# Half-chunk weight pieces stored one after another in memory, and VectorE's first addition of a pair moved ahead of the third quantising

### What is the reference?

```python
def ternary_quant(w):                      # W_up, W_gate: [8192, 2048]; W_down: [2048, 8192]
    scale = jnp.mean(jnp.abs(w)) + EPS     # one scale for the whole matrix
    return jnp.clip(jnp.round(w / scale), -1.0, 1.0) * scale
...
x = layernorm(x + attn(x))                 # low rank: [.., 2048] -> 64 -> 256 -> 64 -> 2048
up   = jnp.einsum('bsd,ed->bse', x, ternary_quant(W_up))
gate = jnp.einsum('bsd,ed->bse', x, ternary_quant(W_gate))
hidden = silu(up) * gate
return layernorm(x + jnp.einsum('bse,de->bsd', hidden, ternary_quant(W_down)))
```

### What does the change do?

In memory each 1 MB chunk is now two pieces of 512 KB, one after the other, where before a piece was every second 4 KB of the chunk. A load of a piece therefore reads one contiguous 512 KB; it still writes 4 KB to each of 128 partitions. In the first stage a chunk that is only summed is read with 8 KB to a partition as before (two neighbouring rows of a piece), and the chunks that stay are read as two pieces. In the loop over groups `add_22` and `gate_22` come ahead of the quantising of the next group's B22. The host code lays the weights out to match.

```diff
-    wu_in = nc.dram_tensor("w_up", [EC, 128, CH], F32, kind="ExternalInput").ap()
+    wu_in = nc.dram_tensor("w_up", [EC, 2, 128, PC], F32, kind="ExternalInput").ap()
...
     def half_of(n, h):
-        return (wu_in, wg_in, wd_in)[n // 64][n % 64][:, PC * h:PC * (h + 1)]
+        return (wu_in, wg_in, wd_in)[n // 64][n % 64, h]
...
-                if i < EC - 1:
-                    e.dma_start(out=slot[i % 8][:], in_=wu_in[sum_chunk(i)]).then_inc(d_w[i % 8], 16)
+                if i < EC - RES:
+                    e.dma_start(out=slot[i % 8][:], in_=wu_in[sum_chunk(i)]
+                                .rearrange("h (q r) x -> (h q) (r x)", r=2)).then_inc(d_w[i % 8], 16)
+                elif i < EC - 1:
+                    e.dma_start(out=slot[i % 8][:].rearrange("p (h x) -> p h x", h=2),
+                                in_=wu_in[sum_chunk(i)].rearrange("h p x -> p h x")).then_inc(d_w[i % 8], 16)
             for q in range(4):
                 e.dma_start(out=slot[7][:, 512 * q:512 * (q + 1)],
-                            in_=wu_in[7][:, 512 * q:512 * (q + 1)]).then_inc(d_l[q], 16)
+                            in_=wu_in[7, q // 2][:, 512 * (q % 2):512 * (q % 2 + 1)]).then_inc(d_l[q], 16)
...
                 gate_11(g)
+                add_22(g)
+                gate_22(g)
                 quant(g + 1, B22)
-                add_22(g)
                 t2(g + 1)
-                gate_22(g)
                 t3(g + 1)
                 add_12(g)
                 quant(g + 1, B21)
```

More of the change, by code:

```diff
@@ L33, in build_core @@
     dvec_in = nc.dram_tensor("d_vec", [1, D], F32, kind="ExternalInput").ap()
-    wu_in = nc.dram_tensor("w_up", [EC, 128, CH], F32, kind="ExternalInput").ap()
-    wg_in = nc.dram_tensor("w_gate", [EC, 128, CH], F32, kind="ExternalInput").ap()
-    wd_in = nc.dram_tensor("w_down", [EC, 128, CH], F32, kind="ExternalInput").ap()
+    wu_in = nc.dram_tensor("w_up", [EC, 2, 128, PC], F32, kind="ExternalInput").ap()
+    wg_in = nc.dram_tensor("w_gate", [EC, 2, 128, PC], F32, kind="ExternalInput").ap()
+    wd_in = nc.dram_tensor("w_down", [EC, 2, 128, PC], F32, kind="ExternalInput").ap()
     out = nc.dram_tensor("out", [T, D], F32, kind="ExternalOutput").ap()
@@ L1020, in by_hidden @@
     def by_hidden(w):
-        return np.ascontiguousarray(np.asarray(w, np.float32).reshape(EC, 128, DC, 128)
-                                    .transpose(0, 3, 2, 1).reshape(EC, 128, CH))
-    wd = np.ascontiguousarray(np.asarray(L0_ffn_W_down, np.float32).reshape(4, 512, 16, 4, 128)
-                              .transpose(0, 2, 4, 3, 1).reshape(EC, 128, CH))
+        return np.ascontiguousarray(np.asarray(w, np.float32).reshape(EC, 128, 2, 8, 128)
+                                    .transpose(0, 2, 4, 3, 1).reshape(EC, 2, 128, PC))
+    wd = np.ascontiguousarray(np.asarray(L0_ffn_W_down, np.float32).reshape(4, 512, 16, 2, 2, 128)
+                              .transpose(0, 2, 3, 5, 4, 1).reshape(EC, 2, 128, PC))
     nc = build_core()
```

### What did one profiled run look like?

The page is one execution under the profiler, slowest core; times in us unless marked ns, Lnnn a source line. Parts: engine busy times, 40 slices in busy tenths (PEclk is TensorE's granted clock), DMA queues, the critical chain, the costliest instruction groups (busy, mean ns, idle before and its releaser), DMA issues.

```text
span 1741.2 us, 20376 instructions; the slowest of 8 cores (1695.5 to 1741.2 us)
## 1 busy us (share of the span) xinstructions
PE 1383.5 (79%) x6113; PEld 615.2 (35%) x6113; DVE 943.9 (54%) x1548; ACT 638.1 (37%) x1042; POOL 41.6 (2%) x41
## 2 busy tenths in 40 slices
PE   6433149675999999887776877877899999999997
PEld 3322014232434343333332323332344444444443
DVE  2656546334566566466565655766563353443545
ACT  2655436353666665433333333333411100000104
POOL 1321000000000000000000000000000000000000
PEclk9666569887999999899888898999899999999999
DMA  9999988999999999688888797888866664444655
GB/s 298 334 334 337 334 252 228 247 261 267 297 320 324 317 324 299 200 242 231 253 236 225 233 268 230 238 251 258 258 188 205 205 193 154 161 145 151 209 172 207
DMA packets 107549, 430.45 MB, mean 247 GB/s; under 512 B 11553, under 2 KB 11553, under 8 KB 96305
## 3 DMA queue, kind: packets, MB, share of 16 engines
q1 hardware_dynamic: 70256, 293.11, 53.5%
q10 hardware_dynamic: 37186, 136.04, 27.1%
HBM read 412.33 MB, written 16.78 MB: 246 GB/s over the span
## 4 chain that ended last, share of the span: by engine, by line
DMA 43%; PE 42%; ACT 7%; DVE 4%; issue 3%; ACTq 1%; DVEq 0%; SPq 0%
PE pb L483 24%; DMA sts<-w_down 19%; PE pb L443 15%; DMA stq<-w_up 12%; DMA slot<-w_up 5%; ACT sts L589 4%; DMA slot<-u 3%; DVE blk L802 2%; DMA slot<-w_gate 1%; ACT ost L665 1%; DMA sts<-w_gate 1%; DMA dv_s<-d_vec 1%; PE ps_u L390 1%; DMA z_scr<-slot 0%; ACTq L581 0%
## 5 line engine op out<-in xcount | busy, mean ns | idle before, releaser
L443 PE MATMUL pb<-xs,blk 128*128 128x512 f16 x2048 | 506.9, 403 | 137.8 <-ACT pb L633 100.2
L802 DVE TENSOR_SCALAR blk<-stq,hc 128x1024 int16<-128x1024 f32 x360 | 269.7, 749 | 387.9 <-PE pb L483 210.8
L443 PE MATMUL pb<-x,blk 128*128 128x512 f16 x1536 | 371.9, 394 | 59.4 <-DVE pb L865 58.2
L483 PE MATMUL pb<-blk,hid 128*128 128x512 bf16 x1920 | 414.6, 379 | 0.0
L443 PEld LDWEIGHTS pb<-xs,blk 128*128 128x128 bf16 x2048 | 204.0, 102 | 427.8 <-issue 227.9
L589 ACT ACTIVATE sts<-sts 128x1024 f32<-128x1024 f32 x178 | 188.3, 1058 | 253.3 <-DMA sts<-w_down 244.5
L483 PEld LDWEIGHTS pb<-blk,hid 128*128 128x128 bf16 x1920 | 187.8, 98 | 226.7 <-issue 0.4
L443 PEld LDWEIGHTS pb<-x,blk 128*128 128x128 bf16 x1536 | 153.5, 101 | 261.2 <-issue 97.2
L805 DVE TENSOR_SCALAR blk<-blk 128x1024 bf16<-128x1024 int16 x376 | 160.6, 427 | 40.6 <-DVE blk L802 0.9
L655 ACT ACTIVATE z<-z,nmr,rstd 128x512 f32<-128x512 f32 x32 | 23.0, 801 | 348.5 <-DMA z<-z_scr 348.5
L609 ACT ACTIVATE hid<-pb,hc 128x512 bf16<-128x512 f32 x128 | 85.4, 686 | 136.6 <-DVE pb L865 97.0
(11 more groups left out here) (100 smaller groups left out, 630.6 us busy)
## 6 DMA issues: line engine op xcount, KB each, us to landing
stq<-w_gate SPq DMA_DIRECT2D x128, 512.0 KB, 7.1
sts<-w_down ACTq DMA_DIRECT2D x128, 512.0 KB, 6.6
stq<-w_down SPq DMA_DIRECT2D x128, 512.0 KB, 4.7
slot<-w_up SPq DMA_DIRECT2D x63, 1024.0 KB, 23.0
stq<-w_up SPq DMA_DIRECT2D x112, 512.0 KB, 8.8
slot<-w_gate ACTq DMA_DIRECT2D x78, 512.0 KB, 9.5
sts<-w_gate ACTq DMA_DIRECT2D x50, 512.0 KB, 9.3
slot<-u SPq DMA_DIRECT2D x8, 1024.0 KB, 28.5
```

The lines of the kernel that those rows point to most:

```text
L443: mm = e.matmul(bank[:], w[:, 128 * c:128 * (c + 1)], x[:, HALF * c:HALF * (c + 1)], start=(fresh and c == 0), stop=(c == 7), skip_group_c ...
L483: mm = e.matmul(pb[t][:], hid[:, T * (4 * g + k) + 128 * t:T * (4 * g + k) + 128 * (t + 1)], tern_down(n, k // 2)[:, 512 * (k % 2):512 * ( ...
L802: e.tensor_scalar(out=steps, in0=src[:, lo:hi], scalar1=col(m, 0), scalar2=1.0, op0=ALU.mult, op1=ALU.min).then_inc(v_qa, 1)
```

### What were the times without the change?

| | |
|---|---|
| time, median of 2 | 1793.49 us (1767.75 to 1819.23) |
| the profiled execution's own time | 1742.82 us |
| its span, slowest core (core 0) | 1741.2 us |
| spans of the eight cores | 1695.5 to 1741.2 us |
| TensorE matmul busy | 1383.5 us, 79% of the span |
| VectorE busy | 943.9 us, 54% |
| ScalarE busy | 638.1 us, 37% |
| chain that ended last | DMA 43%, TensorE 42%, ScalarE 7%, VectorE 4% |
| a 512 KB piece of w_up into `stq`, issue to landing, median | 8.8 us |
| a 512 KB piece of w_gate into `stq` | 7.1 us |
| a 512 KB piece of w_down into `sts` (gate groups) | 6.6 us |

### What happened to the run time?

Faster: a run takes 4.5% less time than it did.

| | before | after |
|---|---|---|
| time, median | 1748.77 us (10 executions) | 1666.82 us (11 executions) |
| ratio | | 0.9553, 95% interval 0.9517 to 0.9589 |
| profiled execution's span, slowest core (core 0) | 1741.2 us | 1660.3 us |
| core 0: sums of w_up, until the first scale | 240.2 us | 239.5 us |
| core 0: up groups, from first to second scale | 486.2 us | 457.7 us |

A forecast was written before the change was run, and what follows sets the result against it. Up groups were taken as bound by saturated DMA engines, gate groups by ScalarE's waits for w_down, the down product by TensorE. Gains 15 + 10 + 5 = 30 us, so 1793 - 30 = 1763 us, range 1705 to 1805.

The forecast's parts named there:

- the down product keeps TensorE full: Down product, the last stage: TensorE is kept full there, so no gain was counted.
- the layout gives back 2% of the rate in the up groups: Up groups: contiguous reading instead of alternate 4 KB rows returns 2% over about 500 us, 10 us.
- in the gate groups the landing falls by 0.1 us: Gate groups: four sums through two buffers, 0.1 us off a 6.6 us landing, some 5 us in 32 groups.
- moving add_22 ahead of the third quantising: Up groups: reordering removes most of TensorE's 57.6 us wait, but DMA stays saturated; a quarter counted, 15 us.
- the way to end slower: Group loop: landed pieces quantised later, buffers free 1 us or more later, about 1850 us; slower by over 2%: 0.09.
- the rival: Up and gate groups: if layout caused all the 12%, landings shrink in both, near 1710 us; no own chance given.

### Why the change was worth 4.5%, and the prediction was too small

**The main cause is the layout in memory.** The forecast was 1763 us, the kernel took 1667 us. With the contiguous pieces alone, and VectorE's order as before, the kernel took 0.9533 of the time before (0.9456 to 0.9609); with the whole change 0.9553 (0.9517 to 0.9589). The reordering alone took 1739.04 us, in a single execution, where the kernel before took 1722 to 1745 us on the same chip. A piece whose 128 rows of 4 KB all lie in the same half of their 8 KB is fetched more slowly than one whose rows alternate: exchanging the halves in every second row, with nothing made contiguous, gave 0.9598 (0.9538 to 0.9658).

**Step: the down product keeps TensorE full, nothing is to be had there.** Right. It took 457.4 us before and 457.5 us after, at a granted clock of 1.00.

**Step: the layout gives back 2% of the rate in the up groups, 10 us.** Mechanism right, size wrong. The up groups are bound by what the DMA engines bring (share 0.95 before and after, 137 MB both times), and the rate rose by 6%, from 283 to 300 GB/s: 28.5 us on core 0. The profile before had two stretches of these groups, with 287 and 318 GB/s for each busy DMA time, beside 325 in the first stage, which reads 8 KB to a partition. I took the better stretch as proof that alternate rows need not be slow. It was the worse one that held the loss: from 330 to 500 us it came to 318, the other only to 324. Why the two stretches of before differed stays open. A busy share near 1 does not say that the engines move what they can; the rate has to be read beside it.

**Step: in the gate groups the landing falls by 0.1 us, 5 us in all.** This is the term that failed most, and the largest part of the gain: 51.8 us on core 0, 39.6 us by the medians of the eight cores. The mechanism was named and is borne out: ScalarE sums the pieces of w_down through two buffers, issues the next load only after a sum, and hands its waits to TensorE through the copies. There are 128 sums, so 64 turns, and before a turn took 557.4/64 = 8.7 us, of which 6.6 us were the landing. After, the landing was 5.7 us and a turn 7.9 us, and ScalarE's wait for the pieces fell from 244.5 to 194.2 us. The size was wrong: the landing fell by 0.9 us and not by 0.1. The 0.1 us had no row behind it; it is close to the 2% of the other stage, 0.13 us of 6.6. With 64 turns every 0.1 us of landing is up to 6.4 us of the stage, so the landing deserved the most care of all the terms. Over eight kernels whose landing lay between 5.4 and 6.6 us the stage took 486 to 540 us by the medians of their cores, about 44 us for each microsecond.

**Step: moving add_22 ahead of the third quantising is worth 15 us.** Wrong: no gain that the runs can tell from zero. Added to the layout it moved the ratio by 0.002 the other way, within the intervals; by itself it was timed in a single execution, so a few microseconds either way stay possible. The step counted on TensorE's wait for add_22, the addition of VectorE that its seventh product needs. In the up groups that wait fell from 54.8 to 22.4 us with the whole change, but the layout alone brought it to 29.7. With the reordering alone it was 40.2 us and the time came back elsewhere: add_12, VectorE's other addition, still stands behind the quantising of B22, ScalarE's SiLU waited 54.2 us for it instead of 2.0, and TensorE's waits for ScalarE's copies rose from 16.4 to 35.1 us. I had asked what follows when TensorE goes on sooner, not what still stands behind the late piece.

**Step: the way to end slower, a landed piece that is quantised only after product 5 and the addition, so that buffers come free later, 1850 us.** It did not happen. (Its count of 56 groups was off too: 28 up and 32 gate groups load their pieces.) With the reordering alone the time stayed within that of before, and on core 0 the median landings of pieces in the gate groups were 6.6 and 6.8 us, where before they were 6.6 and 7.1.

**Step: the rival, if the 12% were all due to the layout, about 1710 us.** The 12% are what the worse stretch of the up groups fell short of the first stage, 287 against 325 GB/s for each busy DMA time. In ratio the rival is what happened: 1710/1793 is 0.953, measured were 0.955. The stretch came back to 318, and the landings of the gate groups shrank as it said; those in the up groups did not (8.8 and 8.7 us), only the rate rose. No sum was given behind the 1710, so how much of the agreement is luck cannot be told; the prediction named this size and forecast the smaller one.

**The base.** The forecast started from 1793 us, the median of two executions 51 us apart. With ten executions the kernel before takes 1748.77 us. The forecast ratio was 1763/1793 = 0.983 and the measured one 0.955, so the base does not explain the miss: a gain of 30 us was forecast, and 82 us were measured.

**What it is in the layout.** Five ways to lay out the same pieces of 4 KB rows were run, all with the new order; in ratios to the kernel before they gave: rows 12 KB apart 0.943, contiguous 0.955, halves exchanged in every second row 0.960, rows 24 KB apart 0.970, rows 16 KB apart 0.989. Rows 8 KB apart, the kernel before, are 1 by definition, and the new order alone was not told apart from that. So neither contiguity (12 KB is not contiguous and is best) nor the two pieces sharing 1 MB (the exchanged halves share it too) is the cause; that all rows lie in the same half of their 8 KB parts the three slower layouts (8, 16 and 24 KB) from the three faster ones, but does not give the sizes: 24 KB should then cost as much as 8 KB and costs about half. What in the memory or on the way to it makes such rows slow stays open. The Trainium skill (DMA: Bandwidth & Descriptors, Latency and other measured facts) tells of copies from memory to memory that slow down when the rows lie a large power of two apart, from 214 GB/s to 164 at 2 MiB and 103 at 4 MiB, and that come back to the full rate when 4 KiB of padding are added to the 4 MiB. No run here has rows that far apart; at 8 and 16 KB the runs show a loss that looks alike and the same remedy, whether or not the cause is the same: with 4 KB of padding to a row of 8 KB the landing fell from 6.6 to 5.3 us. The Trainium skill (Perfetto Trace Analysis, Contiguity and DMAs) also says that contiguity only matters within a partition line. By that rule this layout would have moved nothing, as each partition gets its 4 KB either way; the measurement differs and decides, 0.9533 for the layout alone, though it was the address pattern rather than contiguity that counted.

### What carries over to other kernels?

When several cores read the same kind of strided pieces and the DMA share is high, compare GB/s for each busy DMA time between stages and stretches; a stretch that lies 10% below another is worth a trial of the address pattern (contiguous, or rows padded to an odd multiple of their own size, of which 12 KB was tried here), which costs no instruction, though the padding takes half as much memory again. Where a load is issued only when a buffer comes free, multiply a change of its landing by the number of turns of the loop before anything else: that is the most it can give, and here two thirds to nine tenths of it came. When a late instruction is passed by another in an in-order queue, list all that still stands behind it, and who waits for that.

### What did the runs show of the hardware that was not expected?

- Rows of 4 KB that lie 12 KB apart were read faster than rows that follow one another: w_down landed in 5.3 against 5.7 us on core 0, and the ratio to the kernel before was 0.943 against 0.955.
- With halves exchanged in every second row the pieces of w_up landed in 7.2 us on core 0, against 8.7 us contiguous, and the up groups were no shorter for it (453.2 us with the layout alone and 453.2 us here). In this stage the rate counts, not the landing: it was 303 GB/s in both.
- A DMA share of 0.97 went with 278 GB/s before and one of 0.99 with 315 GB/s after, in the same stretch of time, with packets of the same size: the share counts time in which a packet is under way, not what it moves.
